# Time mix: the order of three parts on GpSimd; channel mix: deviations between the sends, normalization on ScalarE; attention: softplus ahead of the router's exponentials

## The chip, the cores and the metric

The kernel runs on one core of a Trainium2 chip. The metric is device time in microseconds of one execution. All matrices are fp32.

## What is computed

Sixteen sequences of 512 tokens with 128 channels pass through four blocks, each added to a residual stream x. The first block (attn_a) is a time mix with a channel mix behind it, the second and fourth are the same mixture of experts (ffn), the third is a linear attention (attn_b). Cut to what matters here:

```python
# time mix, on the normalized x
xm = x * time_mix + xm1 * (1 - time_mix) + xc * combined_mix      # x, x of the token before, and of a neighbour
k = exp(min(xm @ Wk.T, 60)); v = xm @ Wv.T; r = xm @ Wr.T
# a scan over tokens:  y = (a + eu*k*v) / (b + eu*k);  a = ed*a + k*v;  b = ed*b + k
x = x + (sigmoid(r) * y) @ Wo.T
# channel mix, on the normalized x
x = x + sigmoid(xm @ Fr.T) * (square(relu(xm @ Fk.T)) @ Fv.T)
# router of the experts, on the normalized residual: 8 experts, the best 2 of each token
probs = softmax(x @ router_w.T);  token_probs, idx = top_k(probs, 2)
# attention
q, k = softplus(gelu(x @ w1.T + b1) @ w2.T + b2);  v, g = gelu(...)
```

## The kernel before, in words

The program has five phases with a barrier of all engines between them: time mix, channel mix with the router of the first experts, experts, attention with the router of the second experts, experts again. Within a phase a sequence i is one unit of work, and each engine runs one in-order program that the helper `pipelined` writes out: at step s it goes through its list of (lag, part) in the order of the list and does each part for sequence s - lag. So the order of the list is the order of the engine's queue, and a part that waits holds up all that stand behind it. Semaphores link the engines; buffers with [b] are double, by the parity of i.

**Time mix (L157 to L396).** GpSimd's list was (3, mix), (4, gate), (0, rstd). `mix` (L226) adds the two neighbour terms to xm (L229, L231), after ScalarE's `scale` (L335 to L337). `gate` (L233) multiplies sigmoid(r) with the numerator (L238) once VectorE has written num_den (L301). `rstd` (L218) makes 1/sqrt(var) and the shift (L222, L224). TensorE's `kvr` (lag 4) makes k, v, r from xm (L381 to L383), `project` (lag 5) is L392 and L393. VectorE runs (4, clamp) L288, (0, stats) L268, (4, wkv) with the multiply L292, the scan L295, num_den L301 and the reciprocal L304, then (0, aggregate), (4, divide) L309. The clamp waits for kvr's last product; ScalarE's exponential L350 stands between the clamp and L292.

**Channel mix (L399 to L585).** VectorE: place (lag 5), mix (2), rank (4), update (3), router statistics (3), statistics (0), aggregate (0), router normalize (3). GpSimd: eight indirect sends of the sequence's token rows to the experts' input (lag 5, L667), router rstd (lag 3, L658), rstd (lag 0, L441 and L443). A send reads the normalized rows r_normed[b] (L699 writes them) at the slot lists (L768 writes them). So the router's normalize of sequence i waits until the sends of i - 2 have landed (the semaphore `sent[b]`); these are the sends that GpSimd issues in the same step. ScalarE's list: exps (5), affine (2), copy (4), gate (3), normalize (1), relu (2) twice. TensorE's `gate_and_x` makes the gate's product and turns x (L578, L580) ahead of the router's logits (L804).

**Router (class Route).** `rank` (L704) finds the best two of eight logits by 13 waited steps (17 instructions, L722 to L741), `place` (L745) makes the gates and slot lists. In the attention the router's parts have lags 7 and 8 on the same kind of lists, and its normalization stays on VectorE.

**Attention (L1095 and on).** ScalarE's list: copy (4) L1233, gelus (4) L1250, router copy (7), primed (6), router exps (7) L785, log1p (4) with Abs L1257, Exp L1260, Ln L1264. Exp, Ln and Gelu each load a table (ACT_TABLE_LOAD). TensorE's up product L1297 waits for L1233, the second products L1309 feed the Abs.

Of the kernel before, what the change touches and what calls it, by code (L numbers as in the profile page):

```python
# [156 lines left out]
def time_mix(nc, m, x, XP):  # L157

    ctx, sb, sem = phase(nc, "tmix")
    with ctx:  # L160
# [50 lines left out]
        def _(pool):  # L211
# [27 lines left out]

            pipelined(pool, SEQS, (3, mix), (4, gate), (0, rstd))  # L240

# [157 lines left out]
def channel_mix(nc, m, XP, xs, res):  # L399

    ctx, sb, sem = phase(nc, "cmix")
    with ctx:
# [44 lines left out]

        @block.vector
        def _(dve):
# [48 lines left out]
            route.plan(dve)  # L498

        @block.scalar  # L500
        def _(act):
# [10 lines left out]
            def affine(i, b, h):  # L512
                act.wait_ge(transposed, i + 1)
                if past(i, 2):
                    act.wait_ge(out_done, i - 1)
                act.activation(xf[b][:, 1:SEQ + 1], psT[:], ACT.Identity, bias=m.col(B2), scale=m.col(G2))
# [3 lines left out]
            def relu(pair):  # L520
                def part(i, b, h):
# [6 lines left out]
                    if past(i, 2):  # L528
                        act.wait_ge(out_done, i - 1)
                    act.activation(kq[b][:, pair[0]:pair[0] + 2, :], rl[:], ACT.Square).then_inc(k_ready, 1)  # L530
                return part

            def gate(i, b, h):
                act.wait_ge(out_done, i + 1)
                if past(i, 1):
# [13 lines left out]
        def _(pe):  # L549
# [25 lines left out]

            def gate_and_x(i, b, h):
                for j in range(T4):
                    pe.matmul(psG[:, j * P:(j + 1) * P], xm[b][:, j * P:(j + 1) * P], WR, start=True, stop=True)  # L578
                for j in range(T4):
# [29 lines left out]
class Route:  # L609


    def __init__(self, m, xs, sem, sb, x_updated, psT, psLC):
# [3 lines left out]
        self.rv = sb("r_var_eps", [P, T4])  # L616
        self.rs = [sb(f"r_rstd{b}", [P, T4]) for b in range(2)]
        self.nt = [sb(f"r_normed{b}", [P, T4, ROWW]) for b in range(2)]
        self.xf = sb("r_x_fm", [P, SEQ])
        self.lg = sb("logits", [P, T4, E])  # L620
        self.lg2 = sb("logits_but_max", [P, T4, E])
        self.mx = sb("max_1_2", [P, 2, T4])
        self.eq = sb("equals", [P, T4, E])
        self.first = sb("first", [P, 2, T4])
        self.mask = sb("masks", [P, 2, T4, E])
# [3 lines left out]
        self.ssum = sb("exp_sum", [P, T4])  # L629
        self.inv = sb("exp_sum_inverse", [P, T4])  # L630
        self.pk = sb("slot_masked", [P, 2, T4, E])
# [15 lines left out]
        self.step = sem("r_step")  # L647
        self.d_ready, self.exps_done, self.counted = sem("r_less_max_ready"), sem("r_exps_done"), sem("r_counted")
# [3 lines left out]
    RANK, PLACE = 13, 4  # L652
    STEPS = RANK + PLACE
# [6 lines left out]

    def send(self, pool):
        def part(i, b, h):
            pool.wait_ge(self.idx_ready, i + 1)
            pool.sem_inc(self.m.carrier, 1)
            for j in range(T4):
                for k in range(2):
# [7 lines left out]

    def stats(self, dve):
        def part(i, b, h):
# [11 lines left out]
            if past(i, 1):  # L688
                dve.wait_ge(self.rstd_ready, i)
            dve.tensor_scalar(self.rv[:], self.mv[b][:, :, 1], 1.0, LN_EPS, ALU.mult, ALU.add).then_inc(self.var_ready, 1)  # L690
        return part

    def normalize(self, dve):
# [8 lines left out]
        return part  # L702

    def rank(self, dve):  # L704

        m, lg, lg2, mx, eq, first, mask, d = self.m, self.lg, self.lg2, self.mx, self.eq, self.first, self.mask, self.d
        im8 = m.const[:, C_IM8:C_IM8 + E].unsqueeze(1).to_broadcast([P, T4, E])

        def over(x):
            return x.unsqueeze(2).to_broadcast([P, T4, E])  # L710

        def part(i, b, h):
# [19 lines left out]
            done(dve.tensor_tensor(mask[:, 0], im8, over(first[:, 0, :]), ALU.is_equal))  # L732

            done(dve.scalar_tensor_tensor(lg2[:], mask[:, 0], -3e38, lg[:], ALU.mult, ALU.add))
            done(dve.tensor_reduce(mx[:, 1, :], lg2[:], AX, ALU.max))
            dve.tensor_tensor(d[:, :, E], mx[:, 1, :], mx[:, 0, :], ALU.subtract).then_inc(self.d_ready, 1)
            done(dve.tensor_tensor(eq[:], lg2[:], over(mx[:, 1, :]), ALU.is_equal))
            done(dve.tensor_tensor(eq[:], eq[:], im8, ALU.mult))
            done(dve.tensor_reduce(first[:, 1, :], eq[:], AX, ALU.min))
            done(dve.tensor_tensor(mask[:, 1], im8, over(first[:, 1, :]), ALU.is_equal))  # L740
            done(dve.tensor_tensor(self.both[:], mask[:, 0], mask[:, 1], ALU.add))  # L741
# [3 lines left out]
    def place(self, dve):  # L745
# [3 lines left out]
        def part(i, b, h):  # L749
            n = [self.RANK]  # L750

            def done(ins):
                n[0] += 1
                ins.then_inc(self.step, 1)
                dve.wait_ge(self.step, i * self.STEPS + n[0])

            dve.wait_ge(self.exps_done, i + 1)
            done(dve.tensor_reduce(self.ssum[:], self.ex[:, :, 0:E], AX, ALU.add))
            done(dve.reciprocal(self.inv[:], self.ssum[:]))
            dve.tensor_copy(self.nt[b][:, :, R_GATE], self.inv[:])  # L760
            dve.tensor_tensor(self.nt[b][:, :, R_GATE + 1], self.ex[:, :, E], self.inv[:], ALU.mult)
            dve.wait_ge(self.counted, i + 1)
# [332 lines left out]
def attention(nc, m, res, xs, out):  # L1095
# [3 lines left out]
    with ctx:  # L1099
# [128 lines left out]
        def _(act):  # L1228
# [22 lines left out]

            def log1p(i, b, h):
                if past(i, 1):
# [4 lines left out]
                last.then_inc(exp_step, 1)  # L1258
                act.wait_ge(exp_step, i * 2 + 1)
                act.activation(ee[:], ab[:], ACT.Exp, scale=-1.0).then_inc(exp_step, 1)  # L1260
                act.wait_ge(exp_step, i * 2 + 2)
                if past(i, 1):
# [158 lines left out]
```

## Time and profile before

| | us |
|---|---|
| median of 3 runs (lowest, highest) | 1652.37 (1652.28, 1655.02) |
| the profiled execution | 1644.81, span 1643.0 |
| TensorE busy | 1354.4 |
| VectorE busy | 1101.2 |
| GpSimd busy | 926.0 |
| ScalarE busy | 765.9 |

The span is the profile's own, from its first to its last instruction. Busy times are sums over the span; PE is TensorE, DVE VectorE, ACT ScalarE, POOL GpSimd, SP the queue that issues plain DMAs. The first time mix load is issued at 8 us and the first load of the first experts at 491 us. The time mix's last VectorE instruction ends at about 200 us, the channel mix's router at 473 us, the attention's at 1220 us.

### The profile page before, as it was taken

Reading aid. Unit: us, or ns where it says so; the run is one execution under the profiler, and the core shown is the slowest. Engines: PE = TensorE matmul, PEld = TensorE weight load, DVE = VectorE, ACT = ScalarE, POOL = GpSimd, SP = SyncE. Lnnn points to the kernel's source line nnn. Section 1 sums busy time; section 2 is a strip of 40 time slices with the busy share of each in tenths; the row PEclk is TensorE's granted clock in tenths of the full one; section 3 lists DMA queues with packets and bytes.
Section 4 is the critical chain, followed back from the end, with each engine's and each line's share of the span. In section 5 each row is a group of like instructions: output and inputs, shape, how many; then the busy total and the mean of one; then the engine's idle time right before and its main releaser. Section 6 shows DMA issues by size and latency. Waiting matters only on the chain. (4 is left out here: it accounts for less than half of the span.)

```text
span 1643.0 us, 28591 instructions
## 1 busy us (share of the span) xinstructions
PE 1354.4 (82%) x7752; PEld 1087.6 (66%) x7752; DVE 1101.2 (67%) x3229; ACT 765.9 (47%) x1148; POOL 926.0 (56%) x745
## 2 busy tenths in 40 slices
PE   3566568899828999999993788988847999999994
PEld 1333446677717888888883365655636888888884
DVE  5999847777645667667672368776654767676762
ACT  4565355565404444444441667676504444444441
POOL 3666216666653666666664025655561666666665
PEclk9888789999958999999997799999757999999997
DMA  4000001111135666667663012211135766666663
GB/s 142 1 0 0 1 7 50 57 51 52 55 109 157 144 149 146 138 145 155 138 119 59 19 40 67 63 54 45 55 106 139 155 138 140 149 150 137 145 137 32
DMA packets 135213, 149.63 MB, mean 91 GB/s; under 512 B 25713, under 2 KB 98417, under 8 KB 135154
## 3 DMA queue, kind: packets, MB, share of 16 engines
q1 hardware_dynamic: 81602, 110.00, 22.7%
q0 software_dynamic: 53120, 37.79, 16.3%
q10 hardware_dynamic: 432, 1.15, 0.2%
q8 instruction: 26, 0.43, 0.1%
q14 instruction: 33, 0.27, 0.1%
HBM read 97.86 MB, written 51.00 MB: 91 GB/s over the span
## 5 line engine op out<-in xcount | busy, mean ns | idle before, releaser
L1037 ACT ACTIVATE experts_gelu<-bank,experts_b_bg 128x512 f32<-128x512 f32 x312 | 214.0, 686 | 417.0 <-PE bank L985 414.3
L963 POOL DMA_INDIRECT out<-experts_y_tm,experts_places x156 | 249.1, 1597 | 156.8 <-DVE experts_y_tm L1079 82.5
L963 POOL DMA_INDIRECT residual_rows<-experts_y_tm,experts_places x156 | 248.6, 1594 | 153.9 <-DVE experts_y_tm L1079 77.1
L1008 PEld LDWEIGHTS bank<-experts_w_down,experts_hidden 128*128 128x128 f32 x2496 | 290.5, 192 | 9.8 <-issue 2.7
L1008 PE MATMUL bank<-experts_w_down,experts_hidden 128*128 128x128 f32 x2496 | 291.3, 275 | 1.9 <-issue 1.9
L1066 DVE SCALAR_TENSOR_TENSOR experts_hidden<-bank,experts_b_bg,experts_gelu 128x512 f32<-128x512 f32 x312 | 226.8, 747 | 53.7 <-ACT experts_gelu L1037 49.4
L983 PE MATMUL bank<-experts_x_high,experts_w_up_high 128*128 128x512 f32 x624 | 261.0, 418 | 0.6 <-DVE experts_hidden L1066 0.6
L985 PE MATMUL bank<-experts_x_high,experts_w_up_low 128*128 128x512 f32 x624 | 247.8, 397 | 0.0
L984 PE MATMUL bank<-experts_x_low,experts_w_up_high 128*128 128x512 f32 x624 | 247.7, 397 | 0.0
L667 POOL DMA_INDIRECT expert_rows_in<-cmix_r_normed,cmix_slot_lists x128 | 129.6, 1012 | 72.3 <-issue 36.3
L667 POOL DMA_INDIRECT expert_rows_in<-attn_r_normed,attn_slot_lists x128 | 124.2, 971 | 68.8 <-issue 36.2
L985 PEld LDWEIGHTS bank<-experts_x_high,experts_w_up_low 128*128 128x128 f32 x624 | 117.9, 189 | 28.5
L983 PEld LDWEIGHTS bank<-experts_x_high,experts_w_up_high 128*128 128x128 f32 x624 | 118.5, 190 | 23.1 <-DVE experts_hidden L1066 1.1
L984 PEld LDWEIGHTS bank<-experts_x_low,experts_w_up_high 128*128 128x128 f32 x624 | 118.6, 190 | 21.9
L1074 DVE TENSOR_TENSOR experts_y_biased<-bank,experts_w_down 128x512 f32<-128x512 f32 x78 | 53.9, 692 | 110.1 <-PE bank L1008 110.1
L1027 ACT ACTIVATE experts_w_up_high<-experts_w_up 128x1024 fp32r<-128x1024 f32 x78 | 82.7, 1061 | 50.8 <-DMA experts_w_up<-in_moe_up 49.5
L1055 DVE TENSOR_TENSOR experts_w_up_low<-experts_w_up,experts_w_up_high 128x1024 fp32r<-128x1024 f32 x78 | 94.8, 1215 | 0.0
L1297 PE MATMUL bank<-attn_x_fm,attention_weights 128*128 128x512 f32 x128 | 70.6, 684 | 27.9 <-ACT attn_x_fm L1233 18.8
L977 PE MATMUL bank<-constants,experts_x_tm 128*128 128x128 f32 x312 | 48.6, 280 | 48.4 <-DMA experts_x_tm<-expert_rows_in 45.2
L1048 DVE COPY xperts_token_first_gates<-experts_x_tm 128x16 f32<-128x16 f32 x78 | 13.9, 178 | 98.9 <-ACT experts_x_high L1021 98.9
L977 PEld LDWEIGHTS bank<-constants,experts_x_tm 128*128 128x128 f32 x312 | 39.8, 144 | 59.5 <-DMA experts_x_tm<-expert_rows_in 49.4
L1297 PEld LDWEIGHTS bank<-attn_x_fm,attention_weights 128*128 128x128 f32 x128 | 24.5, 215 | 75.0 <-ACT attn_hidden_qk L1250 29.5
(287 smaller groups left out, 2525.4 us busy)
## 6 DMA issues: line engine op xcount, KB each, us to landing
experts_w_up<-in_moe_up SPq DMA_DIRECT2D x78, 512.0 KB, 4.1
experts_w_down<-in_moe_down SPq DMA_DIRECT2D x78, 320.0 KB, 3.0
experts_x_tm<-expert_rows_in SPq DMA_DIRECT2D x78, 264.0 KB, 4.1
expert_rows_in<-filler_rows SPq DMA_DIRECT2D x18, 264.0 KB, 2.4
residual<-in_x SPq DMA_DIRECT2D x16, 256.0 KB, 2.8
residual_rows<-residual SPq DMA_DIRECT2D x16, 256.0 KB, 2.3
residual<-residual_rows SPq DMA_DIRECT2D x16, 256.0 KB, 3.0
out<-residual SPq DMA_DIRECT2D x16, 256.0 KB, 2.3
```

The lines of the kernel that those rows point to most:

```text
L667: pool.indirect_dma_start(self.xs, bass.IndirectOffsetOnAxis(ap=self.idx[b][:, k, j:j + 1], axis=0), self.nt[b][:, j, :], None).then_inc(s ...
L963: pool.indirect_dma_start(res, bass.IndirectOffsetOnAxis(ap=ids[b][:, j:j + 1], axis=0), yt[b][:, j, :], None, compute_op=ALU.add).then_in ...
L977: last = pe.transpose(psT[:, j * P:(j + 1) * P], xt[b][:, j, 0:P], m.ident)
L983: pe.matmul(out, lh, rh, start=True, stop=False)
L984: pe.matmul(out, lh, rl, start=False, stop=False)
L985: return pe.matmul(out, ll, rh, start=False, stop=True)
L1008: last = pe.matmul(psY[b][:, j * P:(j + 1) * P], hd[b][:, c, j * P:(j + 1) * P], wd[b][:, c * P:(c + 1) * P], start=c == 0, stop=c == HID - 1)
L1027: act.activation(wh[b][:], w[b][:], ACT.Copy).then_inc(wh_ready, 1)
L1037: act.activation(gl[c % 2][:], psG[c % 2][:], ACT.Gelu, bias=bu[b][:, HID + c:HID + c + 1]).then_inc(gelu_done, 1)
L1055: dve.tensor_tensor(wl[b][:], w[b][:], wh[b][:], ALU.subtract).then_inc(wl_ready, 1)
L1066: dve.scalar_tensor_tensor(hd[b][:, c, :], psU[c % 2][:], bu[b][:, c:c + 1], gl[c % 2][:], ALU.add, ALU.mult).then_inc(h_ready, 1)
L1297: pe.matmul(psH[c % 2][:], w, xf[b][:], start=True, stop=True).then_inc(up_done, 1)
```

## The change

The time mix's list on GpSimd becomes gate, mix, rstd. In the channel mix the router's normalization moves from VectorE to the end of ScalarE's list, by a scale and a shift that GpSimd makes; GpSimd's sends are split into six and two, with the deviations between them; the x product goes behind the logits on TensorE; VectorE's update waits for it. The rank works on the logits less their maximum and has four instructions fewer, the placing one fewer, both for either router. In the attention Abs and Exp of the softplus go ahead of the router's exponentials.

```diff
 # time mix, GpSimd
-            pipelined(pool, SEQS, (3, mix), (4, gate), (0, rstd))
+            pipelined(pool, SEQS, (4, gate), (3, mix), (0, rstd))
 # channel mix, GpSimd
-            pipelined(pool, SEQS, (5, route.send(pool)), (3, route.rstd(pool)), (0, rstd))
+            pipelined(pool, SEQS, (5, route.send(pool, (0, 1, 2))), (3, route.rstd_and_shift(pool)), (0, rstd),
+                      (5, route.send(pool, (3,))))
 # channel mix, VectorE
                 dve.wait_ge(tanh_ready, i + 1)
+                dve.wait_ge(out_done, i * 2 + 2)
...
-                      (3, update), (3, route.stats(dve)), (0, stats), (0, aggregate), (3, route.normalize(dve)))
+                      (3, update), (3, route.stats(dve, shift=True)), (0, stats), (0, aggregate))
 # channel mix, ScalarE
-                      (2, relu((0, 1))), (2, relu((2, 3))))
+                      (2, relu((0, 1))), (2, relu((2, 3))), (3, route.normalize_shifted(act)))
 # channel mix, TensorE (gate_and_x split into gate and carry_x)
-                      (3, gate_and_x), (4, route.logits(pe)), (2, up), (1, transpose))
+                      (3, gate), (4, route.logits(pe)), (3, carry_x), (2, up), (1, transpose))
 # Route
+    def rstd_and_shift(self, pool):
+        def part(i, b, h):
+            pool.wait_ge(self.var_ready, i + 1)
+            pool.tensor_tensor(self.rs[b][:], self.rv[:], self.m.half[:], ALU.pow).then_inc(self.rstd_ready, 1)
+            pool.wait_ge(self.rstd_ready, i * 2 + 1)
+            pool.tensor_tensor(self.nb[b][:], self.nm[:], self.rs[b][:], ALU.mult).then_inc(self.rstd_ready, 1)
+        return part
...
+            if shift:
+                dve.tensor_scalar(self.nm[:], self.mv[b][:, :, 0], -1.0, None, ALU.mult)
...
+    def normalize_shifted(self, act):
+        def part(i, b, h):
+            act.wait_ge(self.rstd_ready, i * 2 + 2)
+            if past(h, 1):
+                act.wait_ge(self.sent[b], h * (T4 * 2 * 16))
+            for j in range(T4):
+                last = act.activation(self.nt[b][:, j, 0:P], self.m.X[:, i * T4 + j, :], ACT.Identity,
+                                      bias=self.nb[b][:, j:j + 1], scale=self.rs[b][:, j:j + 1])
+            last.then_inc(self.normed, 1)
+        return part
 # rank
-            done(dve.tensor_copy(lg[:], self.psL))
-            done(dve.tensor_reduce(mx[:, 0, :], lg[:], AX, ALU.max))
-            dve.tensor_tensor(d[:, :, 0:E], lg[:], over(mx[:, 0, :]), ALU.subtract)
-            done(dve.tensor_tensor(eq[:], lg[:], over(mx[:, 0, :]), ALU.is_equal))
-            done(dve.tensor_tensor(eq[:], eq[:], im8, ALU.mult))
-            done(dve.tensor_reduce(first[:, 0, :], eq[:], AX, ALU.min))
...
-            dve.tensor_copy(self.nt[b][:, :, R_FIRST], first[:, 0, :])
+            first = self.nt[b][:, :, R_FIRST]
+            done(dve.tensor_reduce(mx[:], self.psL, AX, ALU.max))
+            done(dve.tensor_tensor(d[:, :, 0:E], self.psL, over(mx[:]), ALU.subtract))
+            done(dve.scalar_tensor_tensor(eq[:], d[:, :, 0:E], 0.0, im8, ALU.is_equal, ALU.mult))
+            done(dve.tensor_reduce(first, eq[:], AX, ALU.min))
...
 # exps, both routers
-            act.wait_ge(self.d_ready, i + 1)
-            if past(i, 1):
-                act.wait_ge(self.step, i * self.STEPS)
+            act.wait_ge(self.step, i * self.STEPS + 7)
 # attention, ScalarE (log1p split: exp_minus_abs is its Abs and Exp)
-            pipelined(act, SEQS, (4, copy), (4, gelus), (7, route.copy(act)), (6, primed), (7, route.exps(act)),
-                      (4, log1p))
+            pipelined(act, SEQS, (4, copy), (4, gelus), (7, route.copy(act)), (6, primed), (4, exp_minus_abs),
+                      (7, route.exps(act)), (4, log1p))
```

## Rows read from the trace of the kernel before

**Rows 1.** Busy time by stretch, whole core: stretch, length, then each engine's busy us.
```profile
0.00:150.00 150.00, 80.44 (x293) 47.43 (x294) 127.98 (x234) 83.28 (x156) 84.40 (x83) 0.89 0.13 39
...
330.00:460.00 130.00, 110.06 (x699) 89.16 (x697) 94.13 (x432) 65.85 (x116) 88.12 (x92) 0.93 0.17 56
```

**Rows 2.** VectorE's timeline in the time mix: start us, us, line, operation, count.
```profile
27.62 0.69 DVE L288 TENSOR_SCALAR tmix_k_clamped<-bank 128x512 f32<-128x512 f32 x1 [9.68 <-PE bank L383]
...
29.01 0.69 DVE L292 TENSOR_TENSOR tmix_k_kv<-tmix_k_kv,bank 128x512 f32<-128x512 f32 x1
...
29.73 2.30 DVE L295 TENSOR_TENSOR_SCAN tmix_a_b<-tmix_decay,tmix_k_kv 128x1026 f32<-128x1026 f32 x1
...
32.07 1.28 DVE L301 SCALAR_TENSOR_TENSOR tmix_num_den<-tmix_k_kv,tmix_coefficients,tmix_a_b 128x1024 f32<-128x1024 f32 x1
...
108.93 1.93 DVE L301 SCALAR_TENSOR_TENSOR tmix_num_den<-tmix_k_kv,tmix_coefficients,tmix_a_b 128x1024 f32<-128x1024 f32 x1
```

**Rows 3.** Line L301 over the kernel: count, durations in ns, first and last start.
```profile
L301 DVE SCALAR_TENSOR_TENSOR tmix_num_den<-tmix_k_kv,tmix_coefficients,tmix_a_b x16: 1283/1931/1933, 32.1 to 194.9; 128x1024 f32<-128x1024 f32 x16
```

**Rows 4.** GpSimd's timeline in the time mix: [idle before, what ended it] last.
```profile
21.07 1.09 POOL L231 TENSOR_TENSOR tmix_x_mixed<-tmix_x_mixed,tmix_x_times_next 128x512 f32<-128x512 f32 x1
...
106.82 2.96 POOL L231 TENSOR_TENSOR tmix_x_mixed<-tmix_x_mixed,tmix_x_times_next 128x512 f32<-128x512 f32 x1
...
111.17 1.26 POOL L238 TENSOR_TENSOR tmix_y_fm<-tmix_sigmoid_r,tmix_num_den 128x512 f32<-128x512 f32 x1 [1.40 <-DVE tmix_num_den L301]
```

**Rows 5.** TensorE's timeline in the time mix.
```profile
22.21 2.07 PE L381 MATMUL bank<-tmix_x_mixed,mix_weights 128*128 128x512 f32 x2 [3.39 <-POOL tmix_x_mixed L231]
...
25.78 1.80 PE L383 MATMUL bank<-tmix_x_mixed,mix_weights 128*128 128x512 f32 x2
...
43.30 1.13 PE L381 MATMUL bank<-tmix_x_mixed,mix_weights 128*128 128x512 f32 x2 [1.46 <-POOL tmix_x_mixed L231]
...
45.12 1.02 PE L383 MATMUL bank<-tmix_x_mixed,mix_weights 128*128 128x512 f32 x2
...
200.35 0.80 PE L392 MATMUL bank<-mix_weights,tmix_y_fm 128*128 128x128 f32 x2 [6.48 <-DVE tmix_y_fm L309]
```

**Rows 6.** VectorE's timeline in the channel mix, one turn.
```profile
341.87 1.11 DVE L699 TENSOR_SCALAR cmix_r_normed<-residual,cmix_r_mean_var,cmix_r_rstd 128x128 f32 x4 [0.24 <-DMA expert_rows_in<-cmix_r_normed,cmix_slot_lists]
...
344.06 0.17 DVE L768 CAST cmix_slot_lists<-cmix_slots_float 128x8 uint32<-128x8 f32 x1
...
346.31 0.19 DVE L722 COPY cmix_logits<-bank 128x32 f32<-128x32 f32 x1 [0.64 <-PE bank L804]
...
349.68 0.69 DVE L488 SCALAR_TENSOR_TENSOR cmix_gated<-cmix_tanh_r,bank 128x512 f32<-128x512 f32 x1
...
355.17 0.24 DVE L476 TENSOR_SCALAR cmix_var_eps<-cmix_mean_var 128x4 f32<-128x4 f32 x1
...
356.97 1.11 DVE L699 TENSOR_SCALAR cmix_r_normed<-residual,cmix_r_mean_var,cmix_r_rstd 128x128 f32 x4 [1.56 <-DMA expert_rows_in<-cmix_r_normed,cmix_slot_lists]
```

**Rows 7.** GpSimd's timeline in the same turn: deviation's product, first and eighth send.
```profile
342.87 0.20 POOL L443 TENSOR_TENSOR cmix_minus_mean_rstd<-cmix_minus_mean,cmix_rstd 128x4 f32<-128x4 f32 x1
...
345.06 1.53 POOL L667 DMA_INDIRECT expert_rows_in<-cmix_r_normed,cmix_slot_lists  x1 [1.99 <-DVE cmix_slot_lists L768]
...
354.47 0.96 POOL L667 DMA_INDIRECT expert_rows_in<-cmix_r_normed,cmix_slot_lists  x1 [0.30 <-issue]
...
355.46 1.04 POOL L658 TENSOR_TENSOR cmix_r_rstd<-cmix_r_var_eps,minus_half 128x4 f32<-128x4 f32 x1
```

**Rows 8.** ScalarE's timeline in the same turn: four normalizations.
```profile
346.01 1.64 ACT L509 ACTIVATE cmix_normed<-after_time_mix,cmix_minus_mean_rstd,cmix_rstd 128x128 f32 x4
```

**Rows 9.** The attention: timelines of ScalarE and TensorE, and the page's group of L1297.
```profile
1067.39 1.28 ACT L785 ACT_TABLE_LOAD   x1 [3.94 <-DVE attn_less_max L736]
...
1065.46 1.16 PE L1309 MATMUL bank<-attention_weights,attn_hidden_qk 128*128 128x128 f32 x8
...
L1297 PE MATMUL bank<-attn_x_fm,attention_weights 128*128 128x512 f32 x128 | 70.6, 684 | 27.9 <-ACT attn_x_fm L1233 18.8
```

More of the change, by code:

```diff
@@ L514, in affine @@
                 if past(i, 2):
-                    act.wait_ge(out_done, i - 1)
+                    act.wait_ge(out_done, (i - 1) * 2)
                 act.activation(xf[b][:, 1:SEQ + 1], psT[:], ACT.Identity, bias=m.col(B2), scale=m.col(G2))
@@ L533, in gate @@
             def gate(i, b, h):
-                act.wait_ge(out_done, i + 1)
+                act.wait_ge(out_done, i * 2 + 1)
                 if past(i, 1):
@@ L574, in down, with gate, carry_x @@
                 return part
-            def gate_and_x(i, b, h):
+            def gate(i, b, h):
                 for j in range(T4):
-                    pe.matmul(psG[:, j * P:(j + 1) * P], xm[b][:, j * P:(j + 1) * P], WR, start=True, stop=True)
+                    last = pe.matmul(psG[:, j * P:(j + 1) * P], xm[b][:, j * P:(j + 1) * P], WR, start=True, stop=True)
+                last.then_inc(out_done, 1)
+            def carry_x(i, b, h):
                 for j in range(T4):
@@ L617, in __init__ @@
         self.rs = [sb(f"r_rstd{b}", [P, T4]) for b in range(2)]
+        self.nm = sb("r_minus_mean", [P, T4])
+        self.nb = [sb(f"r_minus_mean_rstd{b}", [P, T4]) for b in range(2)]
         self.nt = [sb(f"r_normed{b}", [P, T4, ROWW]) for b in range(2)]
         self.xf = sb("r_x_fm", [P, SEQ])
-        self.lg = sb("logits", [P, T4, E])
-        self.lg2 = sb("logits_but_max", [P, T4, E])
-        self.mx = sb("max_1_2", [P, 2, T4])
+        self.mx = sb("max", [P, T4])
+        self.d2 = sb("less_max_but_first", [P, T4, E])
         self.eq = sb("equals", [P, T4, E])
-        self.first = sb("first", [P, 2, T4])
+        self.second = sb("second", [P, T4])
         self.mask = sb("masks", [P, 2, T4, E])
@@ L629, in __init__ @@
         self.ssum = sb("exp_sum", [P, T4])
-        self.inv = sb("exp_sum_inverse", [P, T4])
         self.pk = sb("slot_masked", [P, 2, T4, E])
@@ L647, in __init__ @@
         self.step = sem("r_step")
-        self.d_ready, self.exps_done, self.counted = sem("r_less_max_ready"), sem("r_exps_done"), sem("r_counted")
+        self.exps_done, self.counted = sem("r_exps_done"), sem("r_counted")
         self.idx_ready, self.rows_ready, self.filled = sem("r_idx_ready"), sem("r_rows_ready"), sem("r_filled")
         self.sent = [sem(f"r_sent{b}") for b in range(2)]
-    RANK, PLACE = 13, 4
+    RANK, PLACE = 12, 4
     STEPS = RANK + PLACE
@@ L659, in rstd, with send @@
         return part
-    def send(self, pool):
+    def rstd_and_shift(self, pool):
[5 more added lines that the diff above has]
+        return part
+    def send(self, pool, js=range(T4)):
         def part(i, b, h):
@@ L664, in part @@
             pool.sem_inc(self.m.carrier, 1)
-            for j in range(T4):
+            for j in js:
                 for k in range(2):
@@ L673, in all_sent, with stats @@
             pool.wait_ge(self.sent[b], SEQS // 2 * T4 * 2 * 16)
-    def stats(self, dve):
+    def stats(self, dve, shift=False):
         def part(i, b, h):
@@ L688, in part @@
             if past(i, 1):
-                dve.wait_ge(self.rstd_ready, i)
+                dve.wait_ge(self.rstd_ready, i * 2 if shift else i)
+            if shift:
+                dve.tensor_scalar(self.nm[:], self.mv[b][:, :, 0], -1.0, None, ALU.mult)
             dve.tensor_scalar(self.rv[:], self.mv[b][:, :, 1], 1.0, LN_EPS, ALU.mult, ALU.add).then_inc(self.var_ready, 1)
@@ L702, in normalize @@
         return part
+    def normalize_shifted(self, act):
[8 more added lines that the diff above has]
+        return part
     def rank(self, dve):
-        m, lg, lg2, mx, eq, first, mask, d = self.m, self.lg, self.lg2, self.mx, self.eq, self.first, self.mask, self.d
+        m, mx, d2, eq, second, mask, d = self.m, self.mx, self.d2, self.eq, self.second, self.mask, self.d
         im8 = m.const[:, C_IM8:C_IM8 + E].unsqueeze(1).to_broadcast([P, T4, E])
@@ L721, in part @@
             dve.wait_ge(self.logits_done, i + 1)
-            done(dve.tensor_copy(lg[:], self.psL))
-            done(dve.tensor_reduce(mx[:, 0, :], lg[:], AX, ALU.max))
-            dve.tensor_tensor(d[:, :, 0:E], lg[:], over(mx[:, 0, :]), ALU.subtract)
-            done(dve.tensor_tensor(eq[:], lg[:], over(mx[:, 0, :]), ALU.is_equal))
-            done(dve.tensor_tensor(eq[:], eq[:], im8, ALU.mult))
-            done(dve.tensor_reduce(first[:, 0, :], eq[:], AX, ALU.min))
-            dve.tensor_copy(self.nt[b][:, :, R_FIRST], first[:, 0, :])
+            first = self.nt[b][:, :, R_FIRST]
[3 more added lines that the diff above has]
+            done(dve.tensor_reduce(first, eq[:], AX, ALU.min))
             tokens = m.const[:, C_TOKEN + i * T4:C_TOKEN + (i + 1) * T4] if isinstance(i, int) else m.const[:, bass.ds(i * T4 + C_TOKEN, T4)]
             dve.tensor_copy(self.nt[b][:, :, R_TOKEN], tokens)
[L732 to L737, printed above, removed]
+            done(dve.tensor_tensor(mask[:, 0], im8, over(first), ALU.is_equal))
+            done(dve.scalar_tensor_tensor(d2[:], mask[:, 0], -3e38, d[:, :, 0:E], ALU.mult, ALU.add))
+            done(dve.tensor_reduce(d[:, :, E], d2[:], AX, ALU.max))
+            done(dve.tensor_tensor(eq[:], d2[:], over(d[:, :, E]), ALU.is_equal))
             done(dve.tensor_tensor(eq[:], eq[:], im8, ALU.mult))
-            done(dve.tensor_reduce(first[:, 1, :], eq[:], AX, ALU.min))
-            done(dve.tensor_tensor(mask[:, 1], im8, over(first[:, 1, :]), ALU.is_equal))
+            done(dve.tensor_reduce(second[:], eq[:], AX, ALU.min))
+            done(dve.tensor_tensor(mask[:, 1], im8, over(second[:]), ALU.is_equal))
             done(dve.tensor_tensor(self.both[:], mask[:, 0], mask[:, 1], ALU.add))
@@ L755, in done @@
                 dve.wait_ge(self.step, i * self.STEPS + n[0])
+            gate = self.nt[b][:, :, R_GATE]
             dve.wait_ge(self.exps_done, i + 1)
             done(dve.tensor_reduce(self.ssum[:], self.ex[:, :, 0:E], AX, ALU.add))
-            done(dve.reciprocal(self.inv[:], self.ssum[:]))
-            dve.tensor_copy(self.nt[b][:, :, R_GATE], self.inv[:])
-            dve.tensor_tensor(self.nt[b][:, :, R_GATE + 1], self.ex[:, :, E], self.inv[:], ALU.mult)
+            done(dve.reciprocal(gate, self.ssum[:]))
+            dve.tensor_tensor(self.nt[b][:, :, R_GATE + 1], self.ex[:, :, E], gate, ALU.mult)
             dve.wait_ge(self.counted, i + 1)
@@ L1250, in gelus, with exp_minus_abs @@
                     act.activation(out, psH[c % 2][:], ACT.Gelu, bias=m.col(bias)).then_inc(gelu_done, 1)
-            def log1p(i, b, h):
+            def exp_minus_abs(i, b, h):
                 if past(i, 1):
@@ L1259, in log1p @@
                 act.wait_ge(exp_step, i * 2 + 1)
+                if past(i, 1):
+                    act.wait_ge(ln_done, i)
                 act.activation(ee[:], ab[:], ACT.Exp, scale=-1.0).then_inc(exp_step, 1)
+            def log1p(i, b, h):
                 act.wait_ge(exp_step, i * 2 + 2)
```

2 lines of the change are left out of this document (1 added, 1 removed).

## The prediction

> **What bounds the kernel now.** I read the busy times by stretch first, then in each changed phase the timelines of the engines over one turn (one sequence of 512 tokens), always asking which wait ends last. In the time mix VectorE is busy for 128 of 150 us, the fill included, and TensorE for 80 [rows 1]: VectorE sets the pace there. From the first to the last num_den its 15 turns take (194.9 + 1.28) - (32.07 + 1.28) = 162.8 us, 10.9 each [rows 2, 3]. In the channel mix no engine is full (VectorE 94 of 130, GpSimd 88) [rows 1], so a loop of waits must be at work, and the turn shows which. Count from T = 344.23, when the slot lists are written [rows 6]. GpSimd issues its first send at T+0.83 and ends the eighth at T+11.2 [rows 7]. VectorE's router normalization of the sequence two further on overwrites a buffer that those sends read, so it waits for their landing, till T+12.74 [rows 6]. From its start to the next slot lists it is 2.36 us. Together 15.10, which is the distance of the two normalizations in the rows. In the attention the turn passes through ScalarE: TensorE's idle time ahead of L1297 is 27.9 us in all, 18.8 of it for ScalarE's attn_x_fm [rows 9]. The experts are not touched and keep their time.
>
> **Time mix: the adds come behind the gate.** No instruction is added or removed; an order is turned round. What the adds cost others can be read: alone the second add takes 1.09 us, beside the scan 2.96 [rows 4]; num_den alone 1.28, after that add 1.93 [rows 2]. The Trainium skill, SBUF — State Buffer, "Who interferes with whom", has the rule for it: a VectorE instruction with two SBUF inputs and a GpSimd one that reads SBUF exclude each other, and one with a single SBUF input does not. By that rule, the trace agrees; the gate's multiply beside the one-input reciprocal takes its plain 1.26 [rows 4]. So VectorE would win 0.65 us on num_den in each of 12 turns, 8 us.
>
> But the adds of sequence i also feed TensorE's k, v, r product of i (L381 to L383), and VectorE's clamp of i waits for that. Before, GpSimd did them ahead of the gate of i-1. Now its queue holds them until the gate of i-1, which waits for num_den of i-1. That closes a loop of one turn: num_den(i-1), gate, two adds, product, clamp, exponential, multiply, scan, num_den(i). Its price from rows: the gate's start 0.31 after num_den [rows 2, 4], and 1.26; adds 1.26 (as the gate's shape) and 1.09 with 0.2 of gaps [rows 4]; product 43.30 to 46.14, 2.84 at the full clock [rows 5]; clamp to multiply 29.01 - 27.62 = 1.39, with ScalarE's exponential inside; multiply to scan 0.72; scan to num_den 2.34; num_den 1.28 [rows 2]. Sum 12.7 us with the port gain in it, against 10.9: 15 x 12.7 = 191, 28 us more. VectorE's other work (reciprocal, statistics, division) fits into the 4 us that it now waits, so nothing else is late.
>
> That is the lower bound, because TensorE's idle time gathers into one gap of some 7 us ahead of the product. Behind idle times of that kind TensorE began at the lower level, 1.2 GHz: the product behind 3.39 us took from 22.21 to 27.58, 5.37 us, nearly twice 2.84, and behind 6.48 us idle a pair of 128 columns took 0.80 us, where a pair of 512 takes 1.02 at 2.4 GHz [rows 5]. With 5.37 the loop is 15.25 us, 15 x 15.25 = 229, 66 more: the upper bound. I take 14.8, near the rows with long idle times: 222, **+59 us**.
>
> **Channel mix.** Four edits. (1) VectorE's four normalizations go to ScalarE, to the end of its step: 1.64 us there, by the row of the same shape, for 1.11 [rows 6, 8]. (2) GpSimd does six sends, both deviations with their products, then two sends. (3) The rank has 13 instructions for 17: 3.37 us now, 0.20 each [rows 6]; four fewer, but one more that is waited for: -0.6 (bounds -0.3 and -0.8). The placing loses one copy, 0.08. (4) TensorE's x product goes behind the logits; update waits for it, but it ends during the rank: zero, and if the cover failed, under 1 us.
>
> The loop of the landing stays, since the normalization still waits for all eight sends of the same step, and now every piece of (2) lies in it. From T: six sends end at T+8.7 (the eighth less two spacings of 1.27) [rows 7]. Router deviation and product, 1.04 and 0.27, hide behind VectorE's statistics. The second deviation needs VectorE's var_eps of L476: written at 355.41, T+11.2, now less 0.6 (rank), less 0.2 (logits earlier), plus 0.08 (minus-mean): T+10.45. Wait 0.15, deviation and product 1.04 + 0.07 + 0.20: T+11.9. Two sends, 0.3 + 0.96 + 0.3 + 0.96: T+14.4. Landing as now, 1.54: T+15.95. ScalarE's normalization 1.64: T+17.6. The exponentials stand behind it in ScalarE's queue and the placing needs them: 0.2, an estimate from the short operations of the rows, then 2.36 - 1.11 - 0.08 = 1.17: T+19.0. TensorE idles longer and may be slower when it resumes: 0 to 1 us, I take 0.2. So 19.2 for 15.1, +4.1 in the 11 turns in which the second deviation exists, and +2.5 (17.6) in the three after them: 45 + 7.5 = **+53 us**. Bounds: if VectorE is never late, 18.2, which gives +41; with the slower clock in every turn 20.2, +66.
>
> **Attention.** The softplus's two Abs and Exp no longer stand behind the router's exponentials, so ScalarE need not wait for the rank. At 1067.39 it had waited 3.94 us for L736 [rows 9]; the last input of its Abs, TensorE's L1309, ended at 1066.6 [rows 9]. It can start 0.8 us sooner, and the first Abs (0.5) lies ahead of that too: 1.25 us a turn, 15 turns, 19 us. It is given back where TensorE is busy anyway: its idle time for attn_x_fm, 18.8 us, is the cap [rows 9]. Turns with less than 1.25 idle gain less. I take **-13** (bounds 0 and -19); the shorter rank only lengthens waits here.
>
> **Sum.** 59 + 53 - 13 = +99 us, on the profiled execution's 1644.8 (span 1643.0): 1744. The median of the runs shown is 1652.4, 7.6 above it, so 1751 for a median.
>
> **The rivals.** *The port decides (faster).* If the product of i does not in fact wait for the gate of i-1, the time mix gains its 8 us; with the attention's 13 and nothing in the channel mix 1652 - 21 = 1631. For it: the stretched adds and num_den are real [rows 2, 4]. Against: GpSimd's queue is in order, and in the rows TensorE starts L381 0.05 us after the adds [rows 4, 5]. It decides only if a turn's slack ahead of the clamp exceeds the loop's 12.7 us less VectorE's own 10.2 (10.9 less 0.65); none is left. The skill's rule on the shared port is this rival's ground. *Only one loop bites.* If the channel mix's turn were set by GpSimd's issue alone, with deviations in its idle time, it would stay at 15.1: 1652 + 59 - 13 = 1698. Against: the landing wait stands in the rows. *The change does not do what it says in the attention:* order without gain, 1764, inside the range. *A low clock throughout.* Should TensorE stay at 1.2 GHz in both mixes, both upper bounds hold and the attention gives nothing: 1652 + 66 + 66 = 1784 or somewhat more.
>
> **How the numbers follow.** Both loops bind: 0.80. One only: 0.09. Upper bounds or beyond: 0.05. The port decides: 0.06. The low end takes in the lower bounds of both phases with the attention's full gain, 1652 + 28 + 41 - 19 = 1702; the high end the upper bounds, 1784. About 0.2% is what a measurement can tell here. Faster 0.05, within 0.2% 0.02, slower 0.93.
>
> **What would show it.** Right: VectorE idles 2 to 5 us ahead of L288's clamp in every turn of the time mix, released by TensorE; num_den at 1.28 and both adds near 1.3 and 1.1; turns of 13 to 15 us. In the channel mix ScalarE's new normalization is released by the DMA landing, two sends stand behind the deviations, and slot lists are 18 to 20 us apart. In the attention the table load no longer waits for the rank. Wrong: adds of a sequence ahead of the gate's end, clamps without a wait, or slot lists still 15 us apart. Then the queue order does not bind as I read it, and the first rival or the second holds.

## The result, and the profile after

The changed kernel takes 1762.68 us in the median of 4 runs (1760.3 to 1765.1); the kernel before, on the same chip, 1652.32. The ratio is 1.0713, 95% interval 1.0667 to 1.0759: 110 us slower. The profiled execution took 1765.14, its span is 1763.4, against 1644.81 and 1643.0.

Where the 120 us between the two spans lie follows from two instructions that run once a turn: num_den (L301) marks the time mix, the slot lists mark the two routers (L768 before, L790 after, by first and last start).

| stretch | before | after | change |
|---|---|---|---|
| time mix, first to last num_den | 162.8 | 219.0 | +56.2 |
| channel mix, first to last slot lists | 220.6 | 281.6 | +61.0 |
| attention, first to last slot lists | 246.3 | 253.2 | +6.9 |
| everything else (experts, fills, drains) | 1013.3 | 1009.6 | -3.7 |

The page's busy line, and TensorE's granted clock in 40 slices, after:

```profile
PE 1389.9 (79%) x7752; PEld 1115.1 (63%) x7752; DVE 1061.5 (60%) x3021; ACT 794.1 (45%) x1212; POOL 901.4 (51%) x761
...
PEclk8777768888988599999999779888985999999998
```

VectorE and GpSimd have less to do than before, and the kernel takes longer: it waits. In the stretches of the two changed phases (windows; the third number from the end is the granted clock) the clock is lower than in [rows 1]:

```profile
20.00:250.00 230.00, 111.26 (x392) 65.22 (x392) 152.94 (x213) 98.48 (x180) 75.50 (x73) 0.74 0.04 10
307.00:588.00 281.00, 203.56 (x1147) 165.24 (x1146) 137.53 (x616) 132.14 (x251) 144.85 (x167) 0.83 0.13 41
```

**Time mix.** One turn after the change, on VectorE, which answers to [rows 2]:

```profile
103.70 1.28 DVE L301 SCALAR_TENSOR_TENSOR tmix_num_den<-tmix_k_kv,tmix_coefficients,tmix_a_b 128x1024 f32<-128x1024 f32 x1
105.02 3.35 DVE L304 RECIPROCAL tmix_one_over_den<-tmix_num_den 128x512 f32<-128x512 f32 x1
...
108.87 0.68 DVE L309 TENSOR_TENSOR tmix_y_fm<-tmix_y_fm,tmix_one_over_den 128x512 f32<-128x512 f32 x1
114.69 0.69 DVE L288 TENSOR_SCALAR tmix_k_clamped<-bank 128x512 f32<-128x512 f32 x1 [5.14 <-PE bank L383]
...
116.16 0.69 DVE L292 TENSOR_TENSOR tmix_k_kv<-tmix_k_kv,bank 128x512 f32<-128x512 f32 x1
...
119.21 1.28 DVE L301 SCALAR_TENSOR_TENSOR tmix_num_den<-tmix_k_kv,tmix_coefficients,tmix_a_b 128x1024 f32<-128x1024 f32 x1
```

on GpSimd [rows 4]:

```profile
105.21 1.26 POOL L238 TENSOR_TENSOR tmix_y_fm<-tmix_sigmoid_r,tmix_num_den 128x512 f32<-128x512 f32 x1 [8.55 <-DVE tmix_num_den L301]
106.43 1.26 POOL L229 TENSOR_TENSOR tmix_x_mixed<-tmix_x_mixed,tmix_x_times_prev 128x512 f32<-128x512 f32 x1
107.77 1.09 POOL L231 TENSOR_TENSOR tmix_x_mixed<-tmix_x_mixed,tmix_x_times_next 128x512 f32<-128x512 f32 x1
```

and on TensorE [rows 5]:

```profile
109.10 2.05 PE L381 MATMUL bank<-tmix_x_mixed,mix_weights 128*128 128x512 f32 x2 [7.66 <-POOL tmix_x_mixed L231]
...
112.65 1.91 PE L383 MATMUL bank<-tmix_x_mixed,mix_weights 128*128 128x512 f32 x2
```

Read them as one chain: num_den ends at 104.98, the gate starts at 105.21, the second add ends at 108.86, the product runs from 109.10 to 114.56, the clamp starts at 114.69, num_den again at 119.21. That is 15.5 us with nothing missing in between. VectorE's reciprocal and division were over at 109.55, and it sat idle for 5.14 us. Both adds take 1.26 and 1.09 us and num_den 1.28: the port is free, as it was meant to be. Line L301 over the kernel [rows 3], and what L288 waited for, in all 16 turns (us, times):

```profile
L301 DVE SCALAR_TENSOR_TENSOR tmix_num_den<-tmix_k_kv,tmix_coefficients,tmix_a_b x16: 1283/1285/1286, 31.5 to 250.5; 128x1024 f32<-128x1024 f32 x16
```

```profile
L288 DVE TENSOR_SCALAR tmix_k_clamped<-bank x16: 691/692/693, 27.1 to 246.1; 128x512 f32<-128x512 f32 x16
its engine sat idle before it (us, times) until:
  PE bank L383: 74.2, 16
```

**Channel mix.** One turn on GpSimd [rows 7], with T = 405.81, the end of the slot lists:

```profile
406.63 0.96 POOL L680 DMA_INDIRECT expert_rows_in<-cmix_r_normed,cmix_slot_lists  x1 [5.46 <-DVE cmix_slot_lists L790]
...
412.94 0.96 POOL L680 DMA_INDIRECT expert_rows_in<-cmix_r_normed,cmix_slot_lists  x1 [0.30 <-issue]
415.58 1.04 POOL L669 TENSOR_TENSOR cmix_r_rstd<-cmix_r_var_eps,minus_half 128x4 f32<-128x4 f32 x1 [1.68 <-DVE cmix_r_var_eps L705]
...
417.23 1.01 POOL L441 TENSOR_TENSOR cmix_rstd<-cmix_var_eps,minus_half 128x4 f32<-128x4 f32 x1 [0.33 <-DVE cmix_var_eps L477]
...
419.07 1.03 POOL L680 DMA_INDIRECT expert_rows_in<-cmix_r_normed,cmix_slot_lists  x1 [0.56 <-issue]
420.41 0.95 POOL L680 DMA_INDIRECT expert_rows_in<-cmix_r_normed,cmix_slot_lists  x1 [0.30 <-issue]
426.81 0.96 POOL L680 DMA_INDIRECT expert_rows_in<-cmix_r_normed,cmix_slot_lists  x1 [5.45 <-DVE cmix_slot_lists L790]
```

ScalarE in the same turn:

```profile
422.82 1.65 ACT L725 ACTIVATE cmix_r_normed<-residual,cmix_r_minus_mean_rstd,cmix_r_rstd 128x128 f32 x4 [6.07 <-DMA expert_rows_in<-cmix_r_normed,cmix_slot_lists]
424.38 0.22 ACT L806 ACTIVATE cmix_exps<-cmix_less_max 128x36 f32<-128x36 f32 x1
```

and VectorE [rows 6]; L749 begins the rank, L490 the update, L705 writes the router's var_eps and L477 that of the channel mix:

```profile
405.64 0.17 DVE L790 CAST cmix_slot_lists<-cmix_slots_float 128x8 uint32<-128x8 f32 x1
...
408.26 0.19 DVE L749 TENSOR_REDUCE cmix_max<-bank 128x4 f32<-128x32 f32 x1 [0.91 <-PE bank L825]
...
411.35 0.69 DVE L490 SCALAR_TENSOR_TENSOR cmix_gated<-cmix_tanh_r,bank 128x512 f32<-128x512 f32 x1 [0.22 <-DVE cmix_both_masks L763]
...
415.33 0.16 DVE L705 TENSOR_SCALAR cmix_r_var_eps<-cmix_r_mean_var 128x4 f32<-128x4 f32 x1
...
416.90 0.16 DVE L477 TENSOR_SCALAR cmix_var_eps<-cmix_mean_var 128x4 f32<-128x4 f32 x1
425.83 0.17 DVE L790 CAST cmix_slot_lists<-cmix_slots_float 128x8 uint32<-128x8 f32 x1
```

Six sends end at T+8.1. Then GpSimd waits 1.68 us for the router's variance, makes its deviation and product, waits another 0.33 for the second variance (L477, ready at T+11.25), makes that deviation and product, pauses 0.56 and issues the last two sends, till T+15.55. Their landing releases ScalarE's normalization at T+17.0; behind it stand the exponentials, then the placing, and the next slot lists are written at T+20.2. The count and the first and last start of the slot lists:

```profile
L790 DVE CAST cmix_slot_lists<-cmix_slots_float x16: 171/172/173, 306.9 to 588.5; 128x8 uint32<-128x8 f32 x16
```

**Attention.** Here the forecast said 13 us less, and it is 7 us more:

```profile
L790 DVE CAST attn_slot_lists<-attn_slots_float x16: 171/172/173, 1087.7 to 1340.9; 128x8 uint32<-128x8 f32 x16
```

TensorE did wait less for ScalarE's x. What it waited for ScalarE's x (us in all, times, longest), between 960 and 1225 us before, and between 1075 and 1345 us after:

```profile
PE bank L1297 <- ACT attn_x_fm L1233: 8.4, 12, 1.6
```

```profile
PE bank L1322 <- ACT attn_x_fm L1254: 3.6, 11, 0.4
```

### The profile page after: what moved, and what is told of

The parts are those of the page before. It is cut to its first block and busy times, and to the rows that moved or that the text cites. A ratio compares the mean times of both kernels' runs of the same rounds, so it can differ in the third digit from the quotient of the medians.

```text
span 1763.4 us, 28513 instructions
## 1 busy us (share of the span) xinstructions
PE 1389.9 (79%) x7752; PEld 1115.1 (63%) x7752; DVE 1061.5 (60%) x3021; ACT 794.1 (45%) x1212; POOL 901.4 (51%) x761
## 5 line engine op out<-in xcount | busy, mean ns | idle before, releaser
L1006 PE MATMUL bank<-experts_x_high,experts_w_up_low 128*128 128x512 f32 x624 | 247.8, 397 | 0.0
L680 POOL DMA_INDIRECT expert_rows_in<-cmix_r_normed,cmix_slot_lists x128 | 125.6, 981 | 117.7 <-DVE cmix_slot_lists L790 78.1
L381 PE MATMUL bank<-tmix_x_mixed,mix_weights 128*128 128x512 f32 x32 | 33.1, 1138 | 117.7 <-POOL tmix_x_mixed L231 117.7
L238 POOL TENSOR_TENSOR tmix_y_fm<-tmix_sigmoid_r,tmix_num_den 128x512 f32<-128x512 f32 x16 | 20.2, 1264 | 151.6 <-DVE tmix_num_den L301 119.7
L381 PEld LDWEIGHTS bank<-tmix_x_mixed,mix_weights 128*128 128x128 f32 x32 | 8.0, 311 | 121.5 <-POOL tmix_x_mixed L231 90.5
```

The source lines that it names most:

```text
L680: pool.indirect_dma_start(self.xs, bass.IndirectOffsetOnAxis(ap=self.idx[b][:, k, j:j + 1], axis=0), self.nt[b][:, j, :], None).then_inc(s ...
L1006: return pe.matmul(out, ll, rh, start=False, stop=True)
```

## The experiments

They ran on other chips than the first comparison; before takes 1641.7 to 1643.8 there, so I give ratios to it. "Time mix", "channel mix" and "attention" are the stretches of the table.

**e1: the time mix's line alone.**

```diff
-            pipelined(pool, SEQS, (3, mix), (4, gate), (0, rstd))
+            pipelined(pool, SEQS, (4, gate), (3, mix), (0, rstd))
```

> The kernel before with GpSimd's list in the time mix alone turned to gate, mix, rstd. If the loop num_den, gate, adds, product, clamp, scan closes and is all of the loss there, the 15 turns take 219 us as in the changed kernel (162.8 before), and the whole is 56 us slower: ratio 1.034. If part of the 219 us came from the other edits, less. If the port decided, 8 us faster.

Ratio 1.0358 (1.0341 to 1.0375), time mix 221.0, channel mix 221.6. One line that removes and adds no instruction makes this loss, about half of the whole (1.0358 of 1.0713). The attention, not one instruction of which is changed here, took 250.5 for 246.3.

**e2: the changed kernel with the sends in one piece.**

```diff
-            pipelined(pool, SEQS, (5, route.send(pool, (0, 1, 2))), (3, route.rstd_and_shift(pool)), (0, rstd),
-                      (5, route.send(pool, (3,))))
+            pipelined(pool, SEQS, (5, route.send(pool)), (3, route.rstd_and_shift(pool)), (0, rstd))
```

> The changed kernel with one line back: GpSimd does all eight sends, then both deviations. My theory puts the loss of the channel mix on the deviations that stand inside the loop of the sends' landing: without them T+11.2, landing 1.54, ScalarE 1.64, exponentials and placing 1.4 make a turn of 15.8 us, 281.6 - 14 x 4.1 = 224 us for the phase, and the whole is 57 us faster than the changed kernel, ratio to before about 1.036. The rival, that ScalarE's normalization and the wait of the exponentials behind it cost the time, leaves the turn at 18 us or more.

Ratio 1.0360 (1.0343 to 1.0378). Slot lists:

```profile
L789 DVE CAST cmix_slot_lists<-cmix_slots_float x16: 171/172/173, 308.9 to 535.4; 128x8 uint32<-128x8 f32 x16
```

226.5 us: the two deviations between the sends, with the waits for their variances, cost 55 us, 281.6 - 226.5. All the other edits of the channel mix together cost 6 (226.5 - 220.6). The rival that blamed ScalarE's normalization falls: the turn is 15.5 us, not 18.

One link is not as the expectation had it. What ScalarE's normalization waited for in e2 (us, times) is mostly the router's deviation product, which now stands right behind the eighth send, and not the landing:

```profile
  POOL cmix_r_minus_mean_rstd L670: 39.3, 10
  DMA expert_rows_in<-cmix_r_normed,cmix_slot_lists: 18.2, 5
```

In one turn the eighth send ends at 414.26 and the product at 415.60, and the normalization starts at 415.82, 1.56 behind the send's end, where the landing took 1.54 in the prediction. The two fall together, so e2 does not say which of them would hold the turn alone.

**e3: the attention's order alone; e4: the shorter rank and placing alone.**

```diff
 # e3
-            pipelined(act, SEQS, (4, copy), (4, gelus), (7, route.copy(act)), (6, primed), (7, route.exps(act)),
-                      (4, log1p))
+            pipelined(act, SEQS, (4, copy), (4, gelus), (7, route.copy(act)), (6, primed), (4, exp_minus_abs),
+                      (7, route.exps(act)), (4, log1p))
```

> The kernel before with only ScalarE's order in the attention changed (Abs and Exp ahead of the router's exponentials). The forecast was 13 us less; the changed kernel's attention took 7 us more. If what I see there (TensorE waits 5 us less for ScalarE, but its clock is lower) has to do with the surroundings, this run's attention takes 240 us or less for 246. If the new order itself lowers the clock or lengthens another wait, it takes 250 or more.

> The kernel before with only the shorter rank and placing of both routers. In the channel mix the loop of the landing does not contain the rank: 0 to -3 us. In the attention ScalarE's exponentials wait for the rank's seventh step, 0.5 us earlier a turn: 0 to -7 us. A rival: fewer VectorE instructions lower nothing and the whole is the same within 2 us.

e3: ratio 0.9991 (0.9967 to 1.0015), attention 247.8. e4: 0.9986 (0.9973 to 1.0000), attention 239.3 in its profiled run, which was the fastest of ten. Neither branch of e3's expectation came out clearly. TensorE's waits for ScalarE's x in the phase, e3 first, then e4:

```profile
PE bank L1301 <- ACT attn_x_fm L1233: 3.8, 11, 0.4
```

```profile
PE bank L1313 <- ACT attn_x_fm L1249: 3.3, 11, 0.4
```

Before it was 8.4. So the order alone takes some 5 us of this wait away, and the shorter rank alone does the same, which the prediction had at nothing; together (after, 3.6) they take away no more. The busy times in the middle of the attention, e3 first, then before:

```profile
973.00:1177.00 204.00, 187.69 (x961) 129.49 (x960) 145.49 (x673) 140.64 (x176) 114.62 (x117) 0.92 0.18 54
```

```profile
974.00:1178.00 204.00, 182.98 (x978) 124.20 (x976) 149.00 (x693) 141.99 (x179) 115.65 (x118) 0.97 0.18 56
```

Before, TensorE was already busy for 183 of 204 us. In e3 it was busy for 188, at a granted clock of 0.92 for 0.97. The phase therefore has to be compared at the same clock. These are its lengths, from first to last slot lists, by the clock granted in that stretch:

| granted clock | attention's code of before | with the change's order |
|---|---|---|
| 0.89 | 246.3 (before), 246.4 (e9) | 242.7 (e7) |
| 0.87 | 250.5 (e1) | 247.8 (e3), 246.1 (e10) |
| 0.86 | | 248.8 (e2) |
| 0.84 | | 253.2 (after), 254.1 (e5), 252.9 (e8) |
| 0.83 | 258.2 (e6) | |

All on the right except e3 have the shorter rank too. Each figure is one execution; that of e7 was the fastest of its six, that of e6 the slowest of its five. The unchanged code alone goes from 246 to 258 us as the clock falls. At the same clock the changed code is 3 to 4 us shorter, about what TensorE's idle time in the stretch lost (33.0 us before, 28.9 in e3, 28.4 after). So the order is worth a few us at most, not 13, and the 7 us more of the changed kernel go with a clock of 0.84 for 0.89. Since the clock fell as low with the unchanged code (e6), it need not be the order's doing; what does set it in this phase is not shown.

**e5: the changed kernel with TensorE kept busy in the time mix.**

```diff
+            def filler(i, b, h):
+                for _ in range(6):
+                    pe.matmul(m.banks[7][:], W["k"], m.zeros[:], start=True, stop=True)
+
-            pipelined(pe, SEQS, (4, kvr), (5, project), (2, transpose))
+            pipelined(pe, SEQS, (4, kvr), (5, project), (2, transpose), (4, filler))
```

> The changed kernel; TensorE does six more products of 512 columns (zeros, into a bank that nothing reads) after each turn of the time mix, so that it idles less. If the loop is a chain of waits whose length hangs on TensorE's clock, the product that feeds the clamp takes 2.84 us instead of 4.5 to 5.4 and the turn 12.7 instead of 14.6: the 15 turns take 191 us instead of 219. If the idle time of TensorE is not what costs, the turn stays at 14.6 or grows, since TensorE has 5 us more work in it.

Time mix 205.7 us: 13 us less than in the change, by work that nobody needs. The whole, two runs, has ratio 1.0658 (1.0588 to 1.0727), and that interval overlaps the change's own (1.0667 to 1.0759): only the stretch shows the gain clearly. The forecast of 191 did not hold, since the lower clock returned in many turns. Two products in a row, first and last line of each, with the idle time ahead:

```profile
107.16 2.05 PE L381 MATMUL bank<-tmix_x_mixed,mix_weights 128*128 128x512 f32 x2 [2.52 <-POOL tmix_x_mixed L231]
...
110.43 1.02 PE L383 MATMUL bank<-tmix_x_mixed,mix_weights 128*128 128x512 f32 x2
...
121.31 1.13 PE L381 MATMUL bank<-tmix_x_mixed,mix_weights 128*128 128x512 f32 x2 [2.49 <-POOL tmix_x_mixed L231]
...
123.13 1.02 PE L383 MATMUL bank<-tmix_x_mixed,mix_weights 128*128 128x512 f32 x2
```

The first began at the lower level and took from 107.16 to 111.45, the second ran at 2.4 GHz, 121.31 to 124.15: 2.84 us. Five of the 15 turns have a fast product: four are 12.5 us long and one 12.9. The ten others are 14.0 to 14.6. So the loop's floor is about what was summed, 12.7, and TensorE's clock makes the rest. num_den at both ends of the slower turn:

```profile
101.75 1.28 DVE L301 SCALAR_TENSOR_TENSOR tmix_num_den<-tmix_k_kv,tmix_coefficients,tmix_a_b 128x1024 f32<-128x1024 f32 x1
...
116.10 1.28 DVE L301 SCALAR_TENSOR_TENSOR tmix_num_den<-tmix_k_kv,tmix_coefficients,tmix_a_b 128x1024 f32<-128x1024 f32 x1
```

**e6: gate, then adds for the sequence after the next.**

```diff
-            pipelined(pool, SEQS, (3, mix), (4, gate), (0, rstd))
+            pipelined(pool, SEQS, (4, gate), (2, mix), (0, rstd))
-            pipelined(act, SEQS, (3, scale), (4, exponentials), (3, affine), (5, store), (1, normalize))
+            pipelined(act, SEQS, (4, exponentials), (2, scale), (3, affine), (5, store), (1, normalize))
-            pipelined(pe, SEQS, (4, kvr), (5, project), (2, transpose))
+            pipelined(pe, SEQS, (4, kvr), (5, project), (1, transpose))
```

> The kernel before, with GpSimd's order gate, mix, rstd as in the change, but the adds done for the sequence after the next (lag 2 for 3; ScalarE's scale at lag 2 behind its exponentials, TensorE's transposes at lag 1). The adds then lie beside the reciprocal and no loop closes. If the port is worth what the rows of before show, num_den takes 1.28 us, the turn is 10.1 to 10.4 us and the 15 turns 155 us or a little less for 162.8: 8 us faster, ratio 0.995. If the loop had another cause than the queue's order, the turn stays at 14 us or more.

Ratio 1.0215 (1.0163 to 1.0266), time mix 195.9: a miss, and my own edit made it. TensorE's lines show it:

```profile
119.89 1.11 PE L372 MATMUL bank<-constants,tmix_normed 128*128 128x128 f32 x4 [5.82 <-ACT tmix_normed L327]
120.79 1.92 PE L381 MATMUL bank<-tmix_x_mixed,mix_weights 128*128 128x512 f32 x2
```

The transposes, now a step earlier, wait for ScalarE's normalization at the end of its list, and the next product stands behind them on TensorE. A second loop of 13.6 us took the place of the first: product, clamp, exponential, the rest of ScalarE's list up to the normalization, transposes, product.

**e9: the same with the transposes back at lag 2, and ScalarE's normalization ahead of its scale.**

```diff
-            pipelined(pool, SEQS, (3, mix), (4, gate), (0, rstd))
+            pipelined(pool, SEQS, (4, gate), (2, mix), (0, rstd))
-            pipelined(act, SEQS, (3, scale), (4, exponentials), (3, affine), (5, store), (1, normalize))
+            pipelined(act, SEQS, (4, exponentials), (1, normalize), (2, scale), (3, affine), (5, store))
```

> The kernel before with the adds two sequences ahead again, but TensorE's transposes stay at lag 2 and ScalarE's list is exponentials, normalize (1), scale (2), affine, store. In e6 the transposes of a step waited for ScalarE's normalization at the end of its list and the next product stood behind them; here the product waits only for adds that were done a turn before. By the theory that only a chain through a queue sets the turn, VectorE is full again: 10.1 to 10.4 us a turn, 155 us for the 15 turns (162.8 before, 195.9 in e6), the whole 8 us under before. If instead gate ahead of adds is bad in itself, 13 us or more remain.

Ratio 0.9938 (0.9915 to 0.9960). L301:

```profile
L301 DVE SCALAR_TENSOR_TENSOR tmix_num_den<-tmix_k_kv,tmix_coefficients,tmix_a_b x16: 1283/1285/1286, 31.5 to 184.2; 128x1024 f32<-128x1024 f32 x16
```

Time mix 152.7 us, 10.2 a turn: the port gain of [rows 2] is there once no loop stands in its way, 10 us. Gate ahead of adds is not bad in itself. e9 moved two things against e6, the transposes and the normalization; which of the two opened the second loop was not tried alone.

**e7: the placing ahead of the normalization**, in the changed kernel with the time mix's list of before and the normalization on VectorE.

```diff
 # GpSimd, channel mix
+            pipelined(pool, SEQS, (3, route.rstd(pool)), (0, rstd), (4, route.send(pool)))
 # VectorE
+            pipelined(dve, SEQS, (2, mix), (4, route.rank(dve)), (3, update), (3, route.stats(dve)), (0, stats),
+                      (0, aggregate), (4, route.place(dve)), (3, route.normalize(dve)))
 # ScalarE: exps at lag 4, last; TensorE: count at lag 4, last
```

> The changed kernel's shorter rank, x product behind the logits and attention, the time mix's list of before, and a channel mix in which the placing (lag 4) stands ahead of VectorE's router normalization and the sends (lag 4) behind both deviations; the landing that the normalization waits for is then a turn older. If the landing's loop is what set the turn at 15.1 us, it falls to VectorE's own chain, 13.4 to 14.2 us: the phase takes 197 us for 220.6, the whole about 20 us less than before, ratio 0.988. If it is set by something else, 15 us remain.

Ratio 0.9869 (0.9818 to 0.9921). Slot lists:

```profile
L789 DVE CAST cmix_slot_lists<-cmix_slots_float x16: 171/171/186, 248.8 to 447.4; 128x8 uint32<-128x8 f32 x16
```

Channel mix 198.5 us for 220.6, turns of 13.4 and 13.8. What VectorE's normalization waited for in the phase (us, times), before and then e7:

```profile
  DMA expert_rows_in<-cmix_r_normed,cmix_slot_lists: 20.0, 12
```

```profile
  DMA expert_rows_in<-cmix_r_normed,cmix_slot_lists: 1.1, 3
```

The landing's loop was what set the turn of the kernel before. e7 carries other edits too; of these the shorter rank and placing alone leave the phase at 219.0 us (e4), and the x product behind the logits was not tried alone.

**e8 and e10: both phases together**, e7 with the time mix of e6 and of e9.

> The last two together: the gains should add, about 28 us less than before, ratio 0.983.

> e7 with the time mix of e9: 22 us and 8 us should add to about 1613 us on this chip where before takes 1642, ratio 0.982, with 155 us for the time mix's turns and 198.5 for the channel mix's.

e8: ratio 1.0052 (1.0022 to 1.0083) where 0.983 was expected. It has e6's loop: the channel mix keeps 198.5, the time mix takes 193.5, and the gains did not add. e10: 1602.25 us where before takes 1642.84, ratio 0.9738 (0.9706 to 0.9770), time mix 152.8, channel mix 198.4. It beats both kernels, by 2.6% and by some 9%. The channel mix is as expected and the time mix 2 us shorter, and the whole is 11 us better than the 1613 expected and 8 better than the gains of e7 and e9 added up (by the medians 41 us, against 23 and 10). The intervals of the two allow that much; where it would come from is not shown.

## Why the prediction was right, and where a step missed

The time is 1762.7 for 1751, inside the range; slower was given 0.93. The two mixes carry it, by the chains that were foretold. The attention had the wrong sign.

- **Time mix, +59:** measured +56. The chain is there link by link, the floor is 12.5 us (e5) for 12.7 summed, and 14.6 was the mean turn for 14.8 taken. The product came out at 4.2 to 5.5 us. Right, and e1 shows that the line alone does it.
- **The rival of the port:** its mechanism is real (both adds and num_den at their plain times), but it decided nothing here. e9 shows what it is worth: 10 us for the 8 given. num_den gains 0.65 us in twelve turns, and the scan, 2.51 us in the mean of these turns before and 2.40 in e9, gains too. The Trainium skill's rule in SBUF — State Buffer, "Who interferes with whom", that a VectorE instruction with two SBUF inputs and a GpSimd one that reads SBUF exclude each other, agrees with these times.
- **Channel mix, +53:** measured +61. The turn is 19.9 in the first 11 intervals for 19.2. The chain is link by link the one forecast, but in the turn shown the second variance is ready at T+11.25 for T+10.45. The rank saved 0.28 us (3.37 to 3.09), not 0.6: of its 13 waited steps 12 are left, where the prediction counted one more, and each takes 0.22. The logits came 0.4 later than before, at the lower clock, where 0.2 earlier was forecast. The pause ahead of the last sends was 0.56 for 0.3. GpSimd's wait of 1.68 us for the router's variance had been forecast as none, but it is no term of its own: behind it GpSimd still waits 0.33 us for the second variance, which holds the last sends. All edits of the channel mix but the split sends cost 6 us in all (e2).
- **Attention, -13:** this step failed. It took the cap from the page's 18.8 us of idle time ahead of L1297 [rows 9]. That group spans the whole phase, and 10.4 of it lie ahead of 960 us, while the pipeline fills. From there on the wait is 8.4 us, and 4.8 of it went; TensorE's whole idle time in the stretch fell by 4.6. TensorE, busy for nine tenths, set the turn itself: "given back where TensorE is busy anyway" had named the right place and not its size. "The shorter rank only lengthens waits here" was wrong too: alone it takes the same wait from 8.4 to 3.3 us (e4). That the clock, 0.84 for 0.89, ate the remainder and more is argued from lengths and clocks side by side; no run held the clock fixed in this phase, so it is not shown.
- On the profiled executions, 120 us were measured (56 + 61 + 7 - 4) for 99 forecast (59 + 53 - 13): the channel mix was taken 8 too low and the attention's gain 20 too high, both on the same side. The medians lie 110 apart. That the median came within 12 us is in part luck: the profiled execution before was 7.6 us below its median and the one after 2.5 above.

## What to carry to other kernels

Before moving a part within an engine's list, write down the loop that the new neighbour closes: what the part ahead waits for, and who waits for the part behind. Where that sum exceeds the busiest engine's turn, it costs the whole sum in every turn, however free each engine is. A part that must stand behind a late one should work for a later item, and what feeds it must not come to stand behind another late part of its own engine's list (e6 against e9). What is waited for in the same step, as a landing, tolerates nothing between its parts; rather let it be the landing of a turn before (e7).

## What the runs showed that I had not expected

GpSimd's deviation of 4 columns (L222) takes 1.0 to 1.4 us in the kernel before. In e9 it comes to lie beside VectorE's scan, which runs from 111.23 to 113.57:

```profile
110.33 1.09 POOL L231 TENSOR_TENSOR tmix_x_mixed<-tmix_x_mixed,tmix_x_times_next 128x512 f32<-128x512 f32 x1
111.38 3.00 POOL L222 TENSOR_TENSOR tmix_rstd<-tmix_var_eps,minus_half 128x4 f32<-128x4 f32 x1
```

3.00 us for four columns, ended 0.81 us after the scan: what stands beside a long instruction can be stretched by nearly all of it, however tiny it is. VectorE did not wait for it there. And useless products can make a phase 13 us shorter (e5), where TensorE's idle time stood ahead of a link of the loop.
